# Key tables, tokens and constants loaded from the first stage on, one norm for batch 0, scatter offsets read directly, row tags put in by ScalarE

## The diff under test

Five SBUF buffers (the position codes, the token weight, the broadcast bias, x and h) are taken in setup and stay; x, text and the three constants are loaded from setup's queue. The key tables stay in SBUF and are loaded in embed. Embed norms once, by a variance that stands for both norms. Attend's context buffer is h's. In routing, ScalarE puts the tags in, and the indirect DMA reads its offsets from the array of positions; GpSimd's loop is written out.

```diff
--- before.py
+++ after.py
@@ -111,6 +111,10 @@
         def sem(name):
             return ctx.enter_context(nc.semaphore(name))
 
+        g.pe_tok, g.wtok, g.bvb, g.x8, g.h = (
+            ctx.enter_context(nc.sbuf_tensor(n, shape, F32)) for n, shape in (
+                ("pe_tok", [P, 8, D]), ("wtok", [F_IN, D]), ("bvb", [P, D]), ("x8", [P, 8, F_IN]), ("h", [P, NT, D])))
+        g.s_x, g.s_const = sem("em_x_in"), sem("em_const")
         wnat = sb("wnat", [P, 5, D])
         wph = sb("wph", [P, 2, D], F16)
         wpl = sb("wpl", [P, 2, D], F16)
@@ -131,11 +135,21 @@
             (g.bk[:, 0:1], io.bk.unsqueeze(1)), (g.gamma[:, 0:1], io.gamma.unsqueeze(1)),
             (g.beta[:, 0:1], io.beta.unsqueeze(1)), (hm[:, :], io.head_mask),
         ]
+        first = [
+            (g.x8[:, :, :], io.x[0:1].rearrange("o a c f -> (o a c) f").rearrange("(t p) f -> p t f", p=P)),
+            (g.h[:, 8:12, :], io.txt[0:1].rearrange("o s d -> (o s) d").rearrange("(t p) d -> p t d", p=P)),
+        ]
+        constants = [(g.pe_tok[:, :, :], io.pe_tok.rearrange("(t p) d -> p t d", p=P)), (g.wtok[:, :], io.Wtok),
+                     (g.bvb[:, :], io.bv.partition_broadcast(P))]
         with nc.Block() as block:
             @block.sync
             def _(sp):
                 for dst, src in loads:
                     sp.dma_start(dst, src).then_inc(s_in, 16)
+                for dst, src in first:
+                    sp.dma_start(dst, src).then_inc(g.s_x, 16)
+                for dst, src in constants:
+                    sp.dma_start(dst, src).then_inc(g.s_const, 16)
...
@@ -195,7 +209,8 @@
     g.mask1 = kept("mask1", [P, 3, DW])
     g.mask2 = kept("mask2", [P, 3, DW], I32)
     g.pick = kept("pick", [P, 2, 2, VW])
-    g.pe_tok, g.wtok, g.bvb = kept("pe_tok", [P, 8, D]), kept("wtok", [F_IN, D]), kept("bvb", [P, D])
+    g.kt = [kept(f"kt{q}", [P, 6, S], F16) for q in range(2)]
+    g.s_kt = ctx.enter_context(nc.semaphore("key_tables"))
     g.s_tables = ctx.enter_context(nc.semaphore("tables"))
     with ExitStack() as c:
         def sb(name, shape, dt=F32):
@@ -207,11 +222,9 @@
         def sem(name):
             return ctx.enter_context(nc.semaphore(name))
 
-        x8 = sb("x8", [P, 8, F_IN])
+        x8, h = g.x8, g.h
         pe_tok, wtok, bvb = g.pe_tok, g.wtok, g.bvb
         xt = sb("xt", [F_IN, 2, CH])
-        h = sb("h", [P, NT, D])
-        z = sb("z", [P, NT, D])
         z2 = [sb(f"z2_{p}", [P, NT, D]) for p in range(2)]
         st = sb("st", [P, NT, 6])
         mv = sb("mv", [P, NT, 2])
@@ -224,14 +237,15 @@
         vals = [sb(f"vals{p}", [P, NH, NT, VW]) for p in range(2)]
         b_xt, b_emb, b_z, b_q, b_k = (bank(n) for n in ("b_xt", "b_emb", "b_z", "b_q", "b_k"))
         b_v = [bank(f"b_v{i}") for i in range(NC)]
...
         s_out = [sem(f"em_out_stored{p}") for p in range(2)]
-        links = 2 * (2 * NT + 3)
+        links = 2 * NT + 3
...
@@ -268,10 +282,8 @@
                         sp.dma_start(io.VS[ds(NH * b, NH)].rearrange("h p n -> p h n"),
                                      vals[p][:, :, :, :].rearrange("p h t w -> p h (t w)")).then_inc(s_out[p], 16)
 
-                load(0)
-                sp.dma_start(pe_tok[:, :, :], io.pe_tok.rearrange("(t p) d -> p t d", p=P)).then_inc(s_const, 16)
-                sp.dma_start(wtok[:, :], io.Wtok).then_inc(s_const, 16)
-                sp.dma_start(bvb[:, :], io.bv.partition_broadcast(P)).then_inc(s_const, 16)
+                for q in range(2):
+                    sp.dma_start(g.kt[q][:, :, :], io.key_tables.rearrange("a p s -> p a s")).then_inc(g.s_kt, 16)
                 for p in range(2):
                     sp.sem_inc(s_out[p], 16 * 5)
                 all_turns(sp, turn)
@@ -344,23 +356,20 @@
                 act.sem_inc(s_full, 1)
 
                 def turn(b, p, nth, ahead, here):
-                    def root(n):
-                        act.wait_ge(s_var, 2 * b + n + 3)
+                    def root():
+                        act.wait_ge(s_var, b + 2)
                         act.activation(std[:, :], var[:, :], ACT.Sqrt).then_inc(s_std, 1)
 
                     if ahead and not here:
-                        root(0)
-                        root(1)
+                        root()
                     if here:
                         for k in range(NC):
-                            if ahead and k == NC - 1:
-                                root(1)
                             cols = slice(k * CH, (k + 1) * CH)
                             act.wait_ge(s_zt, NC * b + k + 1)
                             act.activation(xn[:, cols], b_z[:, :], ACT.Identity, bias=g.beta[:, 0:1],
                                            scale=g.gamma[:, 0:1]).then_inc(s_xn, 1)
-                            if ahead and k == 0:
-                                root(0)
+                            if ahead and k == 1:
+                                root()
                             act.wait_ge(s_qk, NC * b + k + 1)
                             act.wait_ge(s_lo, NC * b + k + 1)
                             if k == 0:
@@ -407,26 +416,28 @@
                     dve.wait_ge(s_hpart, 2 * b + 4)
                     dve.sem_inc(s_h0, 1)
 
-                    for n, (src, dst) in enumerate(((h, z), (z, z2[1 - p]))):
-                        for t in range(NT):
-                            ch.add(dve.bn_stats(st[:, t, :], src[:, t, :]))
-                        ch.settle_apart()
-                        for t in range(NT):
-                            ins = dve.bn_aggr(mv[:, t, :], st[:, t, :])
-                            if t == NT - 1:
-                                ch.add(ins)
-                        ch.settle()
-                        dve.tensor_scalar(var[:, :], mv[:, :, 1], EPS, None, ALU.add).then_inc(s_var, 1)
-                        dve.wait_ge(s_std, 2 * b + n + 3)
-                        ch.add(dve.reciprocal(rstd[:, :], std[:, :]))
-                        ch.settle()
-                        for t in range(NT):
-                            ch.add(dve.tensor_scalar(dst[:, t, :], src[:, t, :], mv[:, t, 0:1], rstd[:, t:t + 1],
-                                                     ALU.subtract, ALU.mult))
-                        ch.settle()
-                        dve.sem_inc(s_z if n else s_hread, 1)
-                        if here:
-                            parts(n)
+                    if here:
+                        parts(0)
+                    for t in range(NT):
+                        ch.add(dve.bn_stats(st[:, t, :], h[:, t, :]))
+                    ch.settle_apart()
+                    for t in range(NT):
+                        ins = dve.bn_aggr(mv[:, t, :], st[:, t, :])
+                        if t == NT - 1:
+                            ch.add(ins)
+                    ch.settle()
+                    dve.tensor_scalar(var[:, :], mv[:, :, 1], 1.0 + EPS, EPS * EPS, ALU.mult, ALU.add).then_inc(s_var, 1)
+                    if here:
+                        parts(1)
+                    dve.wait_ge(s_std, b + 2)
+                    ch.add(dve.reciprocal(rstd[:, :], std[:, :]))
+                    ch.settle()
+                    for t in range(NT):
+                        ch.add(dve.tensor_scalar(z2[1 - p][:, t, :], h[:, t, :], mv[:, t, 0:1], rstd[:, t:t + 1],
+                                                 ALU.subtract, ALU.mult))
+                    ch.settle()
+                    dve.sem_inc(s_hread, 1)
+                    dve.sem_inc(s_z, 1)
                     if here:
                         parts(NC - 1)
                     assert ch.n == links
@@ -527,7 +538,8 @@
             return [sb(f"{name}{p}", shape, dt) for p in range(2)]
 
         basis, rot, mask1, mask2, pick = g.basis, g.rot, g.mask1, g.mask2, g.pick
-        kt, xh, xl = pair("kt", [P, 6, S], F16), pair("xh", [P, S + 4], F16), pair("xl", [P, S + 4], F16)
+        kt, s_kt = g.kt, g.s_kt
+        xh, xl = pair("xh", [P, S + 4], F16), pair("xl", [P, S + 4], F16)
         q3, wp3 = sb("q3", [P, S], F16), sb("wp3", [P, 2 * D], F16)
         vo = pair("vo", [P, NT * VW])
         dgh, dgl = pair("dgh", [P, NT, DW], F16), pair("dgl", [P, NT, DW], F16)
@@ -542,7 +554,7 @@
         pt = sb("pt", [P, TURNS * TC, CH])
         part_max, nm, nmh = sb("part_max", [P, STEPS]), sb("nm", [P, NT]), sb("nmh", [NT, P], F16)
         osb = sb("osb", [P, NH, S])
-        sums, cx = sb("sums", [P, CH]), sb("cx", [P, S])
+        sums, cx = sb("sums", [P, CH]), g.h[:, :, :].rearrange("p t d -> p (t d)")
         score = [bank(f"score{i}") for i in range(3)]
         pre = [bank(f"pre{i}") for i in range(2)]
         shared = [bank(f"shared{i}") for i in range(2)]
@@ -555,7 +567,7 @@
             sem(n) for n in ("root", "half", "variance", "power", "exponent"))
         s_begun = sem("store_begun")
         s_load = [sem("loaded0"), sem("loaded1")]
-        s_turn, s_kt = sem("turn_loaded"), sem("key_tables")
+        s_turn = sem("turn_loaded")
```

(37 more changed lines are left out.)

## The computation

```python
h = jnp.concatenate([x.reshape(8, 1024, 29) @ W + pe, txt], axis=1)     # 8 x 1536 x 128
h = h + attention(layernorm(h))      # attention norms its input once more, with gamma and beta
h = h + moe(layernorm(h))            # 8 experts, hidden 512, top 2
# layernorm(x) = (x - mean) / sqrt(var + 1e-5), no gamma, no beta
# attention: q, k, v of 8 heads of 16; score = ((q + u) k^T + rel_shift((q + v) pos^T)) / sqrt(128)
# moe: i_max = max of the top-2 expert numbers; y = (gelu((x @ w2) * (x @ w1)) @ w3) of expert i_max
#      out = sum over the 2 slots of (y where kept, else x) * softmax score
```

## Baseline

| | before |
|---|---|
| median of 3 runs | 4337.15 us (4336.89 to 4339.39) |
| profiled execution | 4338.93 us, span 4337.2 us |
| mean granted TensorE clock | 0.951 of full speed |
| busy, share of the span | PE 89%, VectorE 63%, ScalarE 46%, GpSimd 18% |
| setup / embed / to the first attend work of TensorE | ends at 16.4 us / ends at 82.4 us / 97.8 us |
| first scatter / last scatter / first row load of the experts | 3889.3 us / 4036.5 us / 4047.3 us |

### Profiler output for the unedited kernel

The page is one execution under the profiler, slowest core; times in us unless marked ns, Lnnn a source line. Parts: engine busy times, 40 slices in busy tenths (PEclk is TensorE's granted clock), DMA queues, the critical chain, the costliest instruction groups (busy, mean ns, idle before and its releaser), DMA issues. The chain is left out here.

```text
span 4337.2 us, 93487 instructions
## 1 busy us (share of the span) xinstructions
PE 3871.6 (89%) x32414; PEld 2271.8 (52%) x32415; DVE 2721.4 (63%) x4793; ACT 1983.5 (46%) x3497; POOL 767.2 (18%) x826
## 2 busy tenths in 40 slices
PE   2899999999999899999999999999999999640698
PEld 1455545554555455555555455545554555430597
DVE  3666666666666666666666666666666666570244
ACT  1355545554555455544555455545554555210354
POOL 1111111111111111111111111111111111127444
PEclk8799999999999999999999999999999999855799
DMA  3011101111111111101110111111110000455321
GB/s 122 22 35 36 32 24 34 36 32 30 34 39 32 28 34 36 34 22 33 34 36 22 33 34 36 32 31 34 36 32 20 22 27 18 138 189 178 93 83 51
DMA packets 163875, 203.49 MB, mean 47 GB/s; under 512 B 35152, under 2 KB 125903, under 8 KB 162396
## 3 DMA queue, kind: packets, MB, share of 16 engines
q1 hardware_dynamic: 153612, 170.18, 13.4%
q0 software_dynamic: 9808, 27.37, 1.7%
HBM read 127.44 MB, written 85.46 MB: 49 GB/s over the span
## 5 line engine op out<-in xcount | busy, mean ns | idle before, releaser
L920 ACT ACTIVATE pt<-score 128x512 f32<-128x512 f32 x2304 | 1365.9, 597 | 1299.6 <-PE score L588 1280.6
L588 PE MATMUL score<-xh,kt 128*128 128x512 f16 (+9 forms) x7552 | 1829.8, 298 | 33.3 <-DMA xh<-nmh 28.2
L984 DVE TENSOR_REDUCE part_max<-pre 128x1 f32<-128x512 f32 x2304 | 1523.2, 688 | 379.5 <-PE pre L651 292.2
L588 PE MATMUL score<-xl,kt 128*128 128x512 f16 (+9 forms) x3776 | 1110.5, 296 | 0.0
L588 PEld LDWEIGHTS score<-xh,kt 128*128 128x128 f16 x7552 | 714.7, 97 | 463.5 <-DMA xh<-nmh 69.8
L651 PE MATMUL pre<-kt,xh 126*128 126x512 f16 (+10 forms) x4288 | 869.4, 284 | 21.6 <-ACT xh L878 11.4
L651 PEld LDWEIGHTS pre<-kt,xh 126*128 126x128 f16 (+1 forms) x4288 | 368.0, 106 | 417.6 <-DVE part_max L984 160.2
L598 PE MATMUL o_bank<-pt,vo 128*32 128x512 f32 x4608 | 534.2, 596 | 0.0
L1093 POOL TENSOR_TENSOR dgl<-dt,dgh 128x387 f16<-128x387 f32 x256 | 229.4, 896 | 1441.6 <-ACT dgh L882 1441.6
L1090 POOL TENSOR_TENSOR af<-ta,tb 128x512 f32<-128x512 f32 x192 | 243.0, 1267 | 1351.8 <-DVE tb L961 1323.9
L588 PEld LDWEIGHTS score<-xl,kt 128*128 128x128 f16 x3776 | 370.1, 98 | 206.6 <-issue 39.6
(11 more groups left out here) (227 smaller groups left out, 3805.4 us busy)
## 6 DMA issues: line engine op xcount, KB each, us to landing
kt<-k_parts SPq DMA_DIRECT2D x192, 96.0 KB, 3.0
routed_rows<-in_blank SPq DMA_DIRECT2D x64, 225.8 KB, 3.1
ex_rows<-routed_rows SPq DMA_DIRECT2D x56, 258.0 KB, 2.8
vo<-v_rows SPq DMA_DIRECT2D x64, 192.0 KB, 2.4
v_rows<-valsc SPq DMA_DIRECT2D x21, 512.0 KB
q<-q_parts SPq DMA_DIRECT2D x64, 96.0 KB, 2.0
xh<-q_parts SPq DMA_DIRECT2D x128, 48.0 KB, 2.9
xl<-q_parts SPq DMA_DIRECT2D x128, 48.0 KB, 2.3
```

The source lines that it names most:

```text
L588: ins = pe.matmul(out[:, x - lo:y - lo], w, r, start=(i == 0), stop=(i == len(passes) - 1))
L920: act.activation(pt[:, TC * (m // TC % TURNS) + m % TC, :], score[m % 3][:, :], ACT.Exp).then_inc(s_exp, 1)
L984: dve.tensor_reduce(part_max[:, n:n + 1], pre[PLACE[n] % 2][:, :], AX.X, ALU.max).then_inc(s_max, 1)
```

## Expected

The prediction took the middle 3600 us as bound by TensorE and untouched, with savings in three serial stretches: 0.5 + 7.5 + 10 + 20 = 38 us, so 4337 - 38 = 4299 us, range 4292 to 4309 us.

## Timing with the edit

Change in run time: -0.77%.

| | before | changed |
|---|---|---|
| median | 4338.91 us (4336.89 to 4340.85, 6 runs) | 4304.07 us (4303.07 to 4308.12, 6 runs) |
| ratio | | 0.9923, 95% interval 0.9911 to 0.9934 |
| profiled execution, span | 4338.93, 4337.2 us | 4303.27, 4301.5 us |
| mean granted TensorE clock | 0.951 | 0.955 |

A forecast was written before the change was run, and what follows sets the result against it.

The forecast's parts named there:

- The early loads bring 0.5 us: Embed: early loads gain only about 0.5 us, since VectorE's first copy stands behind two clears that stay.
- The second norm goes: 7.5 us: Embed: the second norm, from 38.76 us to the transposes at 46.26, is removed, saving 7.5 us.
- The start of attend: 10 us: Start of attend: key tables load in embed, so VectorE's first product moves from 98.97 to about 88.7, saving 10 us.
- Each of 24 rounds loses 0.85 us: 20 us: Routing: GpSimd's copies and the wait for them go, 0.85 us in each of 24 rounds, 20 us in all.
- ScalarE's tags come in time: Routing: a buffer's reload starts 1.7 us after its last scatter's issue, three rounds before need, so tags are ready.
- What is saved there should reach the end whole: Whole kernel: savings in three serial stretches where TensorE waits reach the end whole; the TensorE-bound 3600 us stay untouched.
- A slower kernel by 0.7 us more in each of 64 units: Attention: moved buffers change the units' rhythm, costing 45 us, about 4344 us; chance 0.02 for slower by over 0.2%.
- Setup ends later, or the DMA queue holds a round at 5.9 us: Milder losses: setup's stores queue behind new loads, or DMA holds scatter rounds at 5.9 us, giving 4319 us; no chance given.

## Looking back

### Why the prediction was right, and which of its terms were not

The forecast was 4299 us with 4292 to 4309, and 0.96 for faster; the kernel took 4304.07 us against 4338.91. The main cause of the gain is that three serial stretches outside attention got shorter: GpSimd no longer waits for its own copy in every round of scatters (18.9 us in the trace), TensorE and VectorE no longer wait at the start of attention for a small load issued behind 4.7 MB of tables (11.2 us), and batch 0 is normed once and not twice (7.5 us).

- *The early loads bring 0.5 us.* 0.64 us. TensorE's first transposes moved by 5.9 us, but the copy that reads them stands behind VectorE's two clears of the value buffers and moved only from 23.73 to 23.09.
- *The second norm goes: 7.5 us.* 7.49 us. With the norm put back into the changed kernel the transposes behind it started 7.28 and 7.40 us later than in two traces of the changed kernel, and attention 8.69 and 7.44 us later. At the end of the trace 6.1 us were left of it, against the first of the two; in the medians, from two sets of runs, it was 2.3 us (32.6 us below the kernel before with it, 34.8 without), too little against intervals of 5 to 7 us to say more. From the transposes to the start of attention's block 0.5 us of the gain was lost, which was not in the sum.
- *The start of attend: 10 us.* 11.2 us, for 10 with an error inside. By its own rows the forecast comes to 86.5 + 2 for q and, with the 1.13 us from TensorE's first matmul to VectorE's product, to 89.6 and not 88.7, or 9.4 us. It also kept the time of q's issue: without the tables ahead of them the q loads were out 2.25 us after the block's first clear, before 3.90 us after it. With the tables loaded there again VectorE's first product came 11.1 us later and the kernel took 4315.89 us, 26.4 us below the kernel before of its set and not 34.8. No run issued q from another queue, so it is shown that the tables ahead of it cost this wait, and not whether by the order of the queue or by the bandwidth they take. The Trainium skill, "DMA: Bandwidth & Descriptors", section "Queues, rings and completion order", says that each DMA engine takes the descriptors of a queue in ring order; the trace agrees, for the q loads issued by 78.69 us were there at 90.11, and without tables ahead of them after 1.8 us.
- *Each of 24 rounds loses 0.85 us: 20 us.* Somewhat too much: 18.9 us. A round went from 5.91 to 5.10 us and so lost 0.81, as four scatters take 5.10 and not 5.06 us, and the first round could not gain, which leaves 23. With only one of GpSimd's two copies put back, either the tags or the offsets, a round took 5.80 us, and the scatters took 16.7 us longer than in the changed kernel: the wait behind the copy is the larger part of the cost, 0.82 us from its end to the next scatter instead of 0.30. The first scatter did start 1.6 us earlier against VectorE's work beside it, but the second ran beside VectorE's 8.69 us instruction that makes the low part of the weights, ended 0.86 us behind it and so took 9.50 us, where before it had taken 8.19 us: the third came 9.86 us after that instruction's start in both. The Trainium skill, "SBUF — State Buffer", section "SBUF: two separate sides", says that VectorE and GpSimd share one pair of ports under an exclusive lock, which a VectorE instruction with two inputs in SBUF takes against a GpSimd instruction that reads SBUF. The trace agrees: the low part has two inputs in SBUF, the scatter reads its offsets there, and it took 9.50 us against 0.96 us alone.
- *ScalarE's tags come in time.* They do: a tag written at 3983.03 us is for the round that starts at 3991.11.
- *What is saved there should reach the end whole.* This step did not hold. Attention was longer by 1.25 us in the first pair of traces and by 6.1 us in the pair of the changed kernel and the routing change alone, and the last stretch by 0.78 us in the first. With the routing change alone the kernel took 4317.85 us beside 4305.01 for the whole change, so a head shorter by 17.9 us was worth 12.8 us in the medians. All four traces whose attention starts at 80 to 81 us have it at 3791.6 to 3794.2 us; those that start at 89 to 99 us have 3786.8 to 3790.4. In the second pair a part is the granted clock: the same 29980 matmuls kept TensorE busy for 3589.0 us against 3580.6, 131.5 us of it at the lower clock level against 113.7. In the first pair it is not, for there TensorE was busy 4.0 us less. Whether the rest hangs on the time of the start, on the places of the buffers, or on the spread between runs is not settled.
- *A slower kernel by 0.7 us more in each of 64 units.* It did not come, but 6.1 us over 64 units, 0.1 us in each, was not in the sum either.
- *Setup ends later, or the DMA queue holds a round at 5.9 us.* Neither came: embed's first DMA is issued at 16.45 us against 16.40, and a round takes 5.10 us.

In sum 38 us were forecast and 34.8 us measured in the medians, 35.7 us in the two traces. That the sum is so near is in part luck: the start of attend was counted 1.2 us too low and the scatters 1.1 us too high. The traces' terms: 18.80 for the head against 18, 18.93 for the scatters against 20, and -2.03 for the rest against 0.

### What to carry to other kernels

When GpSimd copies a few bytes ahead of its own indirect DMA, the price is mainly the wait behind the copy and not the copy (0.52 and 0.20 us of the 0.72 that a round took longer): taking out one of two copies brought 2.2 us of 18.9, taking out both brought all, so look for the last instruction that forces the wait. A small load that starts a stage should not be issued behind a large one that could have been started a stage earlier. What is saved ahead of a long stage bound by one engine should be counted with a reserve of a few microseconds, for the stage's own time moves by as much between runs and versions. To see whether that is the clock, look at the busy time of the same matmuls, since a mean clock of two digits is too coarse.

### What the runs showed of the hardware

- An indirect DMA of 128 rows of 1032 bytes keeps GpSimd for 0.96 us, and the next stands 0.30 us behind it; when it waits for a GpSimd copy of 0.20 us it stands 0.82 us behind the copy's end.
- An earlier start into a blocked stretch gains nothing: the second scatter took 8.19 us before and 9.50 us after, and the third was released 9.86 us after the start of VectorE's 8.7 us instruction in both.
- The two key tables, 4.7 MB, issued at 16.45 us beside embed's work delayed nothing up to the transposes of the normed rows: from VectorE's first copy to these transposes it is 38.13 - 23.09 = 15.04 us, and in the kernel before, less the second norm, 46.26 - 23.73 - 7.50 = 15.03 us.
- TensorE's busy time for the same 29980 matmuls ran from 3580.6 to 3592.1 us over eight traces. Less half of what ran at the lower clock level (113.7 to 137.1 us) it is 3523 to 3525 us in all eight.
